# GpSimd's order in one step: the context's halves ahead of the y0 rows, the root of x's variance before the last of them

### Which function is being tuned?

```python
x = x + tanh(g_xattn) * attention(layernorm(x), ctx, mask)   # softmax(xn ctx^T / 32) ctx
xf = layernorm(layernorm(x)) * gamma + beta                  # gamma, beta of the spline layer
tile = best of 64 tiles by sign(xf) @ signatures.T           # within the best of 8 clusters
xs   = xf[16 columns of that tile]
u    = clip((xs - min over the tile's tokens) / (max - min + 1e-8), 0, 1 - 1e-6)
out  = zeros; out[those 16 columns] = (base + slope * local(u)) * output_scale[tile]
x    = x + tanh(g_ffn) * (layernorm(x) + out)
```

### What does the change do?

GpSimd's `first_output` is divided in two. `output_factors` makes YA's and YC's partners as before. `split_context` now follows it, then the y0 rows 0 to 2, then `x_rstd`, then y0 row 3. No instruction's size changes; the first y0 row gets a wait for the factors, which GpSimd made earlier.

```diff
-            def first_output(st):
+            def output_factors(st):
...
+            def first_output(st, which):
+                if st.on(2):
+                    k = st.slot(2)
+                    for i in which if st.batch(2) < NB - KEPT else ():
...
+                        if i == 0:
+                            pool.wait_ge(p_chain, chain.base + chain.local)
                         rows = X[:, st.row_slot(2), i, :]
                         nc.gpsimd.tensor_scalar(rows, rows, YA[:, k, i:i + 1],
                                                 YC[:, k, i:i + 1], ALU.mult, ALU.add).then_inc(y0_ready, 1)
...
                 if last_at(st, 1) or last_at(st, 2):
-                    first_output(st)
+                    output_factors(st)
                 if not last_at(st, 1):
                     y0_slices_of(st)
                 if not (last_at(st, 1) or last_at(st, 2)):
-                    first_output(st)
+                    output_factors(st)
                 split_context(st)
+                first_output(st, range(0, R - 1))
                 x_rstd(st)
+                first_output(st, range(R - 1, R))
                 chain.end(st)
```

More of the change, by code:

```diff
@@ L657, in first_output @@
                         pool.wait_ge(p_chain, chain.base + chain.local).then_inc(y0_factors, 1)
-                    for i in range(R if st.batch(2) < NB - KEPT else 0):
+            def first_output(st, which):
+                if st.on(2):
+                    k = st.slot(2)
+                    for i in which if st.batch(2) < NB - KEPT else ():
                         if i == 0:
```

### What does the profiler show before the change?

The page is one execution under the profiler, slowest core; times in us unless marked ns, Lnnn a source line. Parts: engine busy times, 40 slices in busy tenths (PEclk is TensorE's granted clock), DMA queues, the critical chain, the costliest instruction groups (busy, mean ns, idle before and its releaser), DMA issues.

```text
span 554.7 us, 10698 instructions
## 1 busy us (share of the span) xinstructions
PE 447.7 (81%) x3576; PEld 368.0 (66%) x3576; DVE 468.2 (84%) x960; ACT 367.0 (66%) x687; POOL 404.6 (73%) x508
## 2 busy tenths in 40 slices
PE   1997999999999999999999999899976846667200
PEld 0995888888797878788888978797855612222000
DVE  3327889999889989988989898999989698999990
ACT  1464797878787787879797877778666776223100
POOL 2052788898989888898989898978826601767784
PEclk9999999999999999999999999999987865688655
DMA  7851081735354453718173635343000000000093
GB/s 278 299 200 40 1 322 75 274 147 210 149 195 172 171 199 145 301 43 324 70 287 120 227 152 191 153 152 152 2 0 2 1 1 1 7 4 7 6 352 111
DMA packets 19384, 76.85 MB, mean 139 GB/s; under 512 B 6064, under 2 KB 7040, under 8 KB 17280
## 3 DMA queue, kind: packets, MB, share of 16 engines
q1 hardware_dynamic: 17376, 75.73, 35.7%
q0 software_dynamic: 1664, 0.43, 0.4%
q10 hardware_dynamic: 288, 0.00, 0.0%
HBM read 42.17 MB, written 33.98 MB: 137 GB/s over the span
## 4 chain that ended last, share of the span: by engine, by line
POOL 26%; PE 26%; DVE 23%; issue 16%; ACT 7%; DMA 1%; POOLq 0%; ACTq 0%; DVEq 0%
PE PS L981 8%; POOL X L667 5%; POOL out_dram L709 4%; PE PS L960 4%; DVE X L1344 3%; ACT SG L746 3%; DVE XH L1572 3%; POOL MR L599 3%; DVE ST L1394 3%; PE PS L1049 3%; POOL XH L618 2%; PE PS L994 2%; DVE XH L1375 2%; ACT X L821 2%; DVE XH L1563 2%
## 5 line engine op out<-in xcount | busy, mean ns | idle before, releaser
L981 PE MATMUL PS<-CT,XT 128*128 128x128 f32 x1024 | 135.2, 278 | 0.6 <-ACT XT L746 0.6
L746 ACT ACTIVATE SG<-PS,GB 128x512 f16<-128x512 f32 x128 | 92.8, 773 | 56.3 <-PE PS L994 55.0
L981 PEld LDWEIGHTS PS<-CT,XT 128*128 128x128 f32 x1024 | 123.9, 192 | 4.7 <-issue 3.8
L1375 DVE COPY_PREDICATED XH<-KBITS,XH 128x1024 f32<-128x1024 int32 (+2 forms) x192 | 96.5, 578 | 1.8 <-DVE XH L1375 0.6
L1344 DVE SCALAR_TENSOR_TENSOR X<-PS,COEF,X 128x1024 f32<-128x1024 f32 x64 | 81.8, 1277 | 16.5 <-PE PS L1051 14.5
L709 POOL DMA_INDIRECT out_dram<-XH,IDX x52 | 61.5, 1182 | 32.8 <-DVE XH L1582 18.2
L1394 DVE BATCH_NORM_STATS2 ST<-X 128x6 f32<-128x512 f32 x128 | 81.6, 681 | 4.0 <-DMA X<-in_x_dram 4.0
L746 ACT ACTIVATE XT<-PS 128x512 f32<-128x512 f32 x128 | 73.3, 605 | 10.3 <-PE PS L960 8.6
L960 PE MATMUL PS<-IDENT,X 128*128 128x128 f32 x512 | 78.4, 278 | 0.0
L994 PE MATMUL PS<-IDENT,XH 128*128 128x128 f32 x512 | 75.4, 281 | 1.7 <-ACT XH L781 1.1
L810 ACT ACTIVATE JUNK<-X 128x1024 bf16<-128x1024 f32 x64 | 67.8, 1059 | 6.7 <-DVE X L1344 6.7
(11 more groups left out here) (166 smaller groups left out, 844.9 us busy)
## 6 DMA issues: line engine op xcount, KB each, us to landing
X<-in_x_dram SPq DMA_DIRECT2D x16, 2048.0 KB, 8.1
out_dram<-X SPq DMA_DIRECT2D x64, 512.0 KB, 2.9
CTX<-in_ctx_dram SPq DMA_DIRECT2D x16, 512.0 KB, 8.8
out_dram<-XH,IDX POOLq DMA_INDIRECT x52, 2.1
SLOPE<-L_ffn_spline_slopes_dram SPq DMA_DIRECT2D x1, 64.0 KB, 4.7
XN<-_L_ffn_spline_bases_dram SPq DMA_DIRECT2D x1, 64.0 KB, 2.3
XN<-L_ffn_spline_slopes_dram SPq DMA_DIRECT2D x1, 64.0 KB, 2.3
G<-in_g_xattn_dram ACTq DMA_DIRECT2D x1, 0.5 KB, 2.9
```

The costliest lines, as they stand in the source:

```text
L746: nc.scalar.activation(out, source, function, **more).then_inc(bank_free, 1)
L981: mm = nc.tensor.matmul(keys[:, i, :], XT[:, c % 4, i * P:(i + 1) * P], CT[:, c, :], start=False, stop=(c == NC - 1 and i == R - 1))
L1375: chain.mark(nc.vector.copy_predicated(rows[:, half, D - width:D], KBITS[:, half, n:n + 1].to_broadcast([P, R // 2, width]), rows[:, half, ...
```

### How long did it take before?

| what | value |
|---|---|
| median of 3 runs (lowest to highest) | 555.97 us (555.46 to 559.62) |
| profiled execution: its time, its span | 556.99 us, 554.7 us |
| busy: PE, DVE, ACT, POOL | 81%, 84%, 66%, 73% of the span |
| chain that ended last, by engine | POOL 26%, PE 26%, DVE 23%, issue 16%, ACT 7% |
| PE busy from 258.45 to 283.90 us (one step), granted clock | 24.44 of 25.45 us, 1.00 |
| POOL and DVE busy in the same stretch | 22.86 and 23.23 us |
| DVE L1375, the twelve gathers of the step at 260.91 us | 5.58 us |
| DVE L1375, the twelve gathers of the step at 234.32 us | 5.62 us |

### What did the forecast say?

Pace was put down to a loop of root, VectorE's bias, pick and gathers, GpSimd's statistics and other rows; 2.7 us over 13 steps plus some 2 us made about 4.5 us less: 551.5 us, range 546 to 558 us.

### What happened to the run time?

The edit cost 0.66% of the run time.

The changed kernel takes 560.33 us (median of 20 runs, 555.33 to 565.01), the kernel before 557.19 us beside it (20 runs, 553.67 to 560.58). The ratio is 1.0066, with a 95% interval from 1.0045 to 1.0087: slower by 0.7%. It lies outside the predicted range, on the slow side. The ratio is taken over the fast runs (the one of 565.01 us, a slow one, is left out) and is not the quotient of the two medians, which is 1.0056.

A forecast was written before the change was run, and what follows sets the result against it.

The forecast's parts named there:

- VectorE idles 1.46 us a step for the root, and the earlier root takes that away: On VectorE ahead of the softmax bias: 1.46 us idle for the root of x's variance, in a loop of 25.46 us.
- Bias and gathers start about 1.35 us earlier: On VectorE: one y0 row of 1.35 us moves from ahead of GpSimd's root to behind it, so both start that much earlier.
- Every step looks like the held-up one, with the row hidden in it, 25.25 us a loop: GpSimd's power is held up to the gathers' end; 26.60 less the hidden row's 1.35 gives 25.25 us, against 25.46.
- The sum, 4.5 us less: Whole kernel: 2.7 us from 0.21 us in each of 13 steps, plus some 2 us from steps already held up.
- The strongest way to a slower kernel: GpSimd's hold-up costs its full 1.79 us and only the row's 1.35 returns: 0.44 us in 13 steps, 561.7 us.
- TensorE leaves room for up to 1 us a step: TensorE, busy 24.44 us of 25.45, allows the predicted gain, but no more than 1 us a step.
- The halves only change places: On GpSimd: the context's halves swap places with three y0 rows, and nobody waits for either soon.

### Why was the prediction wrong?

**The cause of the measured time.** The last y0 row, started directly behind the root, holds VectorE's softmax bias: 0.88 us instead of 0.17 in 9 of the 13 steps that have a row there, and the gathers behind it start later and run into GpSimd's next rows (in 7 of these 9 steps the twelve take 7.2 us instead of 5.6). VectorE's busy time rose by 11.9 us (468.2 to 480.1), while the idle time that the earlier root saved was 10.9 us (14.6 to 3.7). With nothing changed but GpSimd's row held back until the bias was made, the kernel took 550.16 us, 0.9877 of before (0.9803 to 0.9951, four runs), where the change took 1.0066 (1.0045 to 1.0087), each against runs of the kernel before beside it. So the immediate start of the row costs the gain. The same wait without the moved row took 1.0042 (1.0011 to 1.0074), so the wait alone isn't it.

A free bias alone isn't enough either. With the bias made behind the pick's maximum and one-hot on VectorE it took 0.16 us, but the kernel took 1.0011 (0.9975 to 1.0048), and all gathers 103.3 us; with the row held back they took 88.6 us, and before 96.5. By the traces, what the wait gives is a free bias and gathers that meet fewer of GpSimd's rows. How much is due to each isn't settled.

The busy times of both engines together say it in one figure, since an instruction that is held counts as busy. They were 872.8 us before and 873.9 us with the change: GpSimd's fell by 10.8 us and VectorE's rose by 11.9, so the holding moved to the engine that sets the pace. Only the two kernels with the moved root and the wait, the two that gained, have less (864.4 and 863.9 us); the other four that ran have 870.5 to 876.9.

**VectorE idles 1.46 us a step for the root, and the earlier root takes that away.** Right: 14.6 us of idle time became 3.7. But GpSimd, which was to run almost without a wait, now waited for VectorE: 8.4 us in nine steps for the variance of which the root is made. The root can't come before it, so VectorE's own work set the loop.

**Bias and gathers start about 1.35 us earlier.** Here the prediction failed. It moved one GpSimd row of 1.2 to 1.35 us to the very moment at which VectorE's bias is due, and counted only the path that the row had left. From the root's end to the first gather it took 3.47 us, where it had taken 2.54; 0.93 us of the 1.35 were lost there, 0.71 of them in the longer bias. The time that VectorE is held was a term that the prediction put at nothing, without a reason. That such a hold happens was in the trace of before, on the other side: GpSimd's power lasted 6.12 us beside the gathers. The prediction used this to price GpSimd and didn't ask what GpSimd's long instructions do to VectorE's short ones.

**Every step looks like the held-up one, with the row hidden in it, 25.25 us a loop.** The trace of before didn't bear that out. In six of its 13 steps the power began just behind the first gather (0.01 to 0.03 us), and only two of them had it at 6.1 us; in the other four it took 2.78 us, and the gathers were the ones that grew:

```profile
362.88 7.33 DVE L1375 COPY_PREDICATED XH<-KBITS,XH 128x1024 f32<-128x1024 int32 x12
362.90 2.78 POOL L596 TENSOR_TENSOR RR<-WV,HALFNEG 128x8 f32<-128x8 f32 x1 [0.18 <-POOL WV L594]
```

Nor was it so in most steps of the changed kernel: since the bias was late, GpSimd's power started 0.12 us before the gathers in the step shown, not after them, was not held up, and the normalised rows then fell on the last gathers. GpSimd's factors ended 7.88 us after the root, not 9.75, and that loop took 25.68 us. With the row held back until the bias the statistics are held up in the steady steps and the loop takes 25.13 us. That is near the 25.25, but partly by luck: the factors end 8.72 us after the root there, and GpSimd idles 0.58 us for the bias.

**The sum, 4.5 us less.** Measured 3.1 us more (560.33 less 557.19). The term that was missing is the time that VectorE is held longer, against which the saved idle time has to be set: 11.9 us more busy time against 10.9 us less idle time for the root.

**The strongest way to a slower kernel** was the hold-up of GpSimd at its full price, 561.7 us. The time came near that figure, but not in that way: in 9 of 13 steps the power wasn't held up at all, and GpSimd even had time to wait for VectorE (0.92 us for the variance and 0.64 us for the reciprocal in one step).

**TensorE leaves room for up to 1 us a step.** The kernel with the row held back until the bias agrees: it took 0.45 us a step less than before, and TensorE had 55% of the chain that ended last.

**The halves only change places.** In the time this held: with them moved alone the kernel took 1.0012 (0.9970 to 1.0053) of before. In the trace it didn't: the gathers took 106.3 us instead of 96.5, and VectorE waited 6.0 us for the root instead of 14.6.

What isn't settled is the size of the loss. The two profiled executions have steps of equal mean length (25.64 and 25.59 us), so they show the gain that vanished, and not the 0.7% beyond it. That the changed kernel is slower, and not just equal, rests on the 20 runs of each. With the root moved alone, 1.0027 (0.9988 to 1.0067), it can't be told from equal.

### What carries over to other kernels?

When a long GpSimd instruction is moved off one path, look at which short VectorE instruction is due at the place where it lands: here a row of 1.2 us cost a bias of four columns 0.7 us, and delayed everything behind it in VectorE's order. Sum the busy time of both engines over the same instructions before and after, since a mean that grows with nothing changed in the instruction can be such a hold. Don't sum one engine alone: with only the context's halves moved, VectorE was busy 11.1 us longer and the time was that of before. If the order is otherwise right, let the long instruction wait for the short one: 0.58 us of idle time a step on GpSimd turned 1.0066 into 0.9877.

### What did the runs show of the hardware?

The holds go both ways. GpSimd's power on eight columns took 1.67 us when it began ahead of the gathers. With the bias made behind the pick's one-hot it took 2.56 us where it began 0.24 us after them. With the wait alone it began 0.10 us after them in several steps, and took 2.7 us in some and 6.0 us in others, so which of the two comes is not told by its start; no run shows what does. VectorE's bias took 0.88 us when it began 0.32 us after the row's start. Where it began 0.11 us after the root's end, with the row started as well by the profile's times, it took 0.16 us. The small copy of LOOK (128x4) took 1.03 us beside the normalised rows in the kernel with the row held back until the bias, and 0.29 us in the step of the changed kernel with a held bias: the time of the other engine's instruction counts, not the size of one's own.

Steps whose starts differ by tenths of a us take different forms. In the changed kernel the bias was held where VectorE's maximum MX ended 0.3 us after the root, and free where MX ended with the root or ahead of it, within 0.1 us; loops from 24.78 to 26.62 us stand side by side in one execution. With the change and the wait ten of the eleven loops from batch 3 to batch 14, taken from bias to bias, lasted 25.13 to 25.18 us.
